# Cross attention: scores on two row tiles of 64 channels, and the last chunk's exponentials taken by ScalarE from PSUM

### What is the reference?

```python
    def _L0_xattn_ref(queries, keys, values, Wq, bq, Wk, bk, Wv, bv, Wo, bo):
        ...
        H, D = (N_HEADS, D_HEAD)          # 16, 16
        q = (queries @ Wq + bq).reshape(N, L, H, D)
        k = (keys @ Wk + bk).reshape(N, S, H, D)
        v = (values @ Wv + bv).reshape(N, S, H, D)
        sm = jnp.einsum('nlhd,nshd->nlhs', q, k) / math.sqrt(D)
        sm = jax.nn.softmax(sm, axis=1)
        attn = jnp.einsum('nlhs,nshd->nlhd', sm, v).reshape(N, L, H * D)
        return attn @ Wo + bo
    ...
    x = x + _L0_xattn_ref(_layernorm(x, axis=-1), ctx_1024, ctx_1024, ...)
```

### Which lines change?

Each half of 128 channels is split into two row tiles of 64 channels, 4 heads each: a score matmul contracts 64 partitions instead of 128, and the two row tiles write different banks. The masked queries hold 4 copies instead of 8, so GpSimd multiplies half as many elements. The factor 1/4 of the scores moves from the exponential into the queries (scale and scaled bias). VectorE's maximum is stored negated, and is added instead of subtracted. For the last chunk VectorE takes the maximum only: ScalarE reads the scores of each head from PSUM, with the negated maximum as bias, writes the exponentials to SBUF and accumulates their sum; it is ScalarE that then releases the half's banks.

```diff
--- before.py
+++ after.py
@@ -199,6 +199,7 @@
     c["ones"] = sb("ones", [P, P])
     c["head32"] = sb("head32", [P, 4])
     c["head16"] = sb("head16", [P, 8])
+    c["head16_half"] = sb("head16_half", [P, 4])
     c["before"] = sb("before", [P, P])
     c["first"] = sb("first", [P, NE])
     c["expert_row"] = sb("expert_row", [P, NE])
@@ -253,6 +254,7 @@
         for d in range(P // 4):
             self.select(c["hidden_bf"][:], ALU.not_equal, 0.0, -4 * d, -1, P, 1)
         self.band(c["head16"][:], 16, 8)
+        self.link(self.nc.gpsimd.tensor_tensor(c["head16_half"][:], c["head16"][:, 0:4], c["head16"][:, 4:8], ALU.add))
 
 
 def linear_attention(nc, rows, x_in, x_out, w, c):
@@ -595,6 +597,7 @@
 
     H, DH = 16, 16
     HC = H // DC
+    HB = HC // 2
     HS = H * S
     W4 = 4 * S
     with ExitStack() as own:
@@ -613,7 +616,8 @@
         xcT = sb("xcT", [P, DC, T + S])
         kT = sb("kT", [P, 2, DC, T])
         qb = sb("qb", [P, DC, S])
-        qm = sb("qm", [P, 2, DC, HC, S])
+        qm = sb("qm", [P, 2, DC, HB, S])
+        bq = sb("bq_scaled", [P, DC])
         vb = sb("vb", [TN, 2, TC, D])
         vm = sb("vm", [TN, TC, H // 2, 64])
         es = sb("es", [TN, TC, HS])
@@ -635,7 +639,7 @@
         s_done, max_done, sub_done = (two(m) for m in ("s_done", "max_done", "sub_done"))
         exp_done, sum_done, vn_done, av_done = (per_chunk(m) for m in ("exp_done", "sum_done", "vn_done", "av_done"))
         aT_done, o_done, xb_done, y_done = (sem(m) for m in ("aT_done", "o_done", "xb_done", "y_done"))
-        chain = sem("chain")
+        chain, bq_done = sem("chain"), sem("bq_done")
 
         def n(k, p):
             return 2 * k + p
@@ -696,18 +700,23 @@
                         scores = ps_s[0:TN, 2 * i:2 * i + 2, 0:W4].rearrange("t b (h n) -> t b h n", h=4)
                         top = mx[:, t, HC * i:HC * (i + 1)].rearrange("t (b h) -> t b h", b=2)
                         dve.wait_ge(s_done[i], TC * n(k, p) + t + 1)
-                        nc.vector.tensor_reduce(top, scores, AX.X, ALU.max).then_inc(max_done[i], 1)
+                        nc.vector.tensor_reduce(top, scores, AX.X, ALU.max, negate=True).then_inc(max_done[i], 1)
+                        if t == TC - 1:
+                            continue
                         dve.wait_ge(max_done[i], TC * n(k, p) + t + 1)
                         after(k, p, dve, av_done[t])
                         nc.vector.tensor_tensor(es[:, t, i * HC * S:(i + 1) * HC * S].rearrange("t (b h n) -> t b h n", b=2, h=4),
                                                 scores, top.unsqueeze(3).to_broadcast([TN, 2, 4, S]),
-                                                ALU.subtract).then_inc(sub_done[i], 1)
+                                                ALU.add).then_inc(sub_done[i], 1)
                 return fn
 
             def summed(t):
                 def fn(k, p):
                     ch.begin()
-                    dve.wait_ge(exp_done[t], n(k, p) + 1)
+                    if t < TC - 1:
+                        dve.wait_ge(exp_done[t], n(k, p) + 1)
+                    else:
+                        dve.wait_ge(sub_done[1], TC * n(k, p) + TC)
                     after(k, p, dve, vn_done[t])
                     if t < TC - 1:
                         ch.link(nc.vector.tensor_reduce(rs[:, t], es[:, t].rearrange("t (h n) -> t h n", h=H), AX.X, ALU.add))
@@ -770,9 +779,9 @@
                         if t > 0 or not (isinstance(k, int) and n(k, p) == 0):
                             pe.wait_ge(sub_done[i], TC * n(k, p) + t)
                         for h in range(2):
-                            last = nc.tensor.matmul(ps_s[0:TN, 2 * i + h, 0:W4], kT[:, p, i, t * TN:(t + 1) * TN],
-                                                    qm[:, p, i, 4 * h:4 * h + 4].rearrange("p h n -> p (h n)"),
-                                                    start=True, stop=True)
+                            r = slice(64 * h, 64 * (h + 1))
+                            last = nc.tensor.matmul(ps_s[0:TN, 2 * i + h, 0:W4], kT[r, p, i, t * TN:(t + 1) * TN],
+                                                    qm[r, p, i].rearrange("p h n -> p (h n)"), start=True, stop=True)
                         last.then_inc(s_done[i], 1)
                 return fn
 
@@ -805,21 +814,27 @@
         @block.scalar
         def _(act):
             act.wait_ge(weights, 16 * 8)
+            nc.scalar.activation(bq[:], bias["q"][:], ACT.Copy, scale=DH ** -0.5).then_inc(bq_done, 1)
+            act.wait_ge(bq_done, 1)
 
             def exps(t):
                 def fn(k, p):
                     for i in range(DC):
-                        half = es[:, t, i * HC * S:(i + 1) * HC * S]
-                        act.wait_ge(sub_done[i], TC * n(k, p) + t + 1)
                         if t < TC - 1:
-                            last = nc.scalar.activation(half, half, ACT.Exp, scale=DH ** -0.5)
+                            act.wait_ge(sub_done[i], TC * n(k, p) + t + 1)
+                            half = es[:, t, i * HC * S:(i + 1) * HC * S]
+                            last = nc.scalar.activation(half, half, ACT.Exp)
                             continue
+                        act.wait_ge(max_done[i], TC * n(k, p) + t + 1)
                         if i == 0:
                             after(k, p, act, sum_done[t])
+                            after(k, p, act, av_done[t])
                         for h in range(HC * i, HC * (i + 1)):
-                            head = es[:, t, h * S:(h + 1) * S]
-                            last = nc.scalar.activation(head, head, ACT.Exp, scale=DH ** -0.5, accum_out=es_sum[:, h:h + 1])
-                    last.then_inc(exp_done[t], 1)
+                            last = nc.scalar.activation(es[:, t, h * S:(h + 1) * S], ps_s[0:TN, h // 4, (h % 4) * S:(h % 4 + 1) * S],
+                                                        ACT.Exp, bias=mx[:, t, h:h + 1], accum_out=es_sum[:, h:h + 1])
+                        last.then_inc(sub_done[i], 1)
+                    if t < TC - 1:
+                        last.then_inc(exp_done[t], 1)
                 return fn
 
             def copy_a(k, p):
@@ -839,7 +854,7 @@
                 if not (isinstance(k, int) and n(k, p) == 0):
                     act.wait_ge(qm_done, DC * n(k, p))
                 for o, bank in enumerate((bank_c, bank_a)):
-                    last = nc.scalar.activation(qb[:, o], bank[:, T:T + S], ACT.Identity, bias=bias["q"][:, o:o + 1])
+                    last = nc.scalar.activation(qb[:, o], bank[:, T:T + S], ACT.Identity, bias=bq[:, o:o + 1], scale=DH ** -0.5)
                 last.then_inc(qb_done, 1)
                 if later(k):
                     act.wait_ge(s_done[1], TC * (n(k, p) - 1))
@@ -860,8 +875,8 @@
                 if later(k):
                     g.wait_ge(s_done[1], TC * (n(k, p) - 1))
                 for i in range(DC):
-                    nc.gpsimd.tensor_tensor(qm[:, p, i], qb[:, i].unsqueeze(1).to_broadcast([P, HC, S]),
-                                            c["head16"][:].unsqueeze(2).to_broadcast([P, HC, S]),
+                    nc.gpsimd.tensor_tensor(qm[:, p, i], qb[:, i].unsqueeze(1).to_broadcast([P, HB, S]),
+                                            c["head16_half"][:].unsqueeze(2).to_broadcast([P, HB, S]),
                                             ALU.mult).then_inc(qm_done, 1)
 
             def biased(k, p):
```

### What did one profiled run look like?

The page is one execution under the profiler, slowest core; times in us unless marked ns, Lnnn a source line. Parts: engine busy times, 40 slices in busy tenths (PEclk is TensorE's granted clock), DMA queues, the critical chain, the costliest instruction groups (busy, mean ns, idle before and its releaser), DMA issues. The chain is left out here.

```text
span 3624.3 us, 48436 instructions
## 1 busy us (share of the span) xinstructions
PE 2672.0 (74%) x15944; PEld 1901.9 (52%) x15944; DVE 2286.1 (63%) x4937; ACT 1245.6 (34%) x3247; POOL 766.2 (21%) x769
## 2 busy tenths in 40 slices
PE   5776899999976888706999992133332999999972
PEld 3554555555544555506999992122331566666651
DVE  5667788888877999830000003699987555555559
ACT  1222445455443444401222220244552333334430
POOL 2000223222223434341000005212210111111112
PEclk9998999999988989958999996555555999999995
DMA  2000000000013000051112114000001000000001
GB/s 61 1 0 18 25 23 22 24 26 22 22 41 129 19 15 18 24 157 44 55 58 82 59 56 106 25 1 1 0 0 37 21 18 17 17 17 17 17 10 41
DMA packets 117240, 121.81 MB, mean 34 GB/s; under 512 B 30620, under 2 KB 108387, under 8 KB 116116
## 3 DMA queue, kind: packets, MB, share of 16 engines
q1 hardware_dynamic: 111380, 107.74, 9.8%
q0 software_dynamic: 5760, 12.87, 1.2%
HBM read 81.86 MB, written 40.54 MB: 34 GB/s over the span
## 5 line engine op out<-in xcount | busy, mean ns | idle before, releaser
L1485 DVE COPY ex_y<-ex_ps_y 112x512 f32<-112x512 f32 x40 | 27.7, 692 | 568.3 <-PE ex_ps_y L1452 568.3
L773 PE MATMUL ca_scores<-ca_qm,ca_kT 128*125 128x448 f32 x768 | 319.4, 552 | 14.6 <-DVE ca_es L702 14.5
L1452 PE MATMUL ex_ps_y<-moe_w,ex_hT 128*112 128x256 f32 x1280 | 282.9, 379 | 0.0
L1442 PE MATMUL ex_ps_h<-ex_xT,moe_w 128*128 128x224 f32 x1280 | 251.3, 355 | 1.1 <-ACT ex_xT L1466 1.1
L1452 PEld LDWEIGHTS ex_ps_y<-moe_w,ex_hT 128*112 128x112 f32 x1280 | 223.3, 177 | 46.8
L1442 PEld LDWEIGHTS ex_ps_h<-ex_xT,moe_w 128*128 128x128 f32 x1280 | 244.2, 192 | 4.5 <-ACT ex_xT L1466 1.5
L1882 PE MATMUL gr_ps_q<-ident_bf,gr_qb 112*128 112x112 bf16 x64 | 8.9, 294 | 301.4 <-DVE gr_qb L1781 301.4
L699 DVE TENSOR_REDUCE ca_mx<-ca_scores 125x8 f32<-125x896 f32 x192 | 208.0, 1083 | 32.7 <-PE ca_scores L773 31.2
L1474 ACT ACTIVATE ex_hT<-ex_ps_h 128x448 f32<-128x448 f32 x160 | 87.1, 544 | 408.2 <-PE ex_ps_h L1442 408.2
L773 PEld LDWEIGHTS ca_scores<-ca_qm,ca_kT 128*125 128x125 f32 x768 | 136.8, 188 | 147.2 <-issue 138.1
L702 DVE TENSOR_TENSOR ca_es<-ca_scores,ca_mx 125x896 f32<-125x896 f32 x192 | 209.5, 1091 | 6.6
(11 more groups left out here) (433 smaller groups left out, 6277.8 us busy)
## 6 DMA issues: line engine op xcount, KB each, us to landing
moe_w<-L_ffn_moe_w SPq DMA_DIRECT2D x16, 1024.0 KB
ca_ct<-ctx SPq DMA_DIRECT2D x32, 375.0 KB
lc_ct<-ctx SPq DMA_DIRECT2D x32, 375.0 KB
expert_in<-ma_zeros SPq DMA_DIRECT2D x7, 1280.0 KB
ex_xr<-expert_in SPq DMA_DIRECT2D x40, 224.0 KB
expert_out<-ex_y SPq DMA_DIRECT2D x40, 224.0 KB
rows_a_x<-x SPq DMA_DIRECT2D x8, 448.0 KB
x<-rows_a_x SPq DMA_DIRECT2D x32, 112.0 KB
```

The lines of the kernel that those rows point to most:

```text
L773: last = nc.tensor.matmul(ps_s[0:TN, 2 * i + h, 0:W4], kT[:, p, i, t * TN:(t + 1) * TN], qm[:, p, i, 4 * h:4 * h + 4].rearrange("p h n -> ...
L1442: last = nc.tensor.matmul(ps_h[h][:, j * R2:(j + 1) * R2], w1s[:, p // PER, i, f * P:(f + 1) * P], xT[:, p % 2, i], start=i == 0, stop=i = ...
L1452: last = nc.tensor.matmul(ps_y[p % 2][0:S, b * D:(b + 1) * D], hT[:, p % 2, f, b * S:(b + 1) * S], w2s[:, p // PER, f], start=f == 0, stop ...
```

### How fast was the old version?

| | us |
|---|---|
| time, median of 3 runs (3613.2 to 3617.43) | 3613.85 |
| span of the profiled execution | 3624.3 |
| VectorE (DVE) busy | 2286.1 (63%) |
| TensorE (PE) busy | 2672.0 (74%) |
| ScalarE (ACT) busy | 1245.6 (34%) |
| GpSimd (POOL) busy | 766.2 (21%) |
| first to last score matmul of the cross attention | 378.6 to 1063.0 |

### Faster or slower?

New time over old: 1.0199, so slower.

| | before | after |
|---|---|---|
| time, median of 4 runs, us | 3613.65 (3613.2 to 3617.43) | 3687.49 (3678.92 to 3689.99) |
| ratio to before, 95% interval | 1 | 1.0199 (1.0185 to 1.0213) |
| span of the profiled execution, us | 3624.3 | 3686.5 |
| first to last score matmul, us | 378.6 to 1063.0: 684.4 | 376.4 to 1132.9: 756.5 |
| VectorE busy, us | 2286.1 | 2227.4 |

The kernel is 2.0% slower, 73.8 us. Nearly all of it lies in the cross attention: 756.5 - 684.4 = 72.1 us, 2.25 us for each of 32 batches, though VectorE works 58.7 us less. (The two profiled spans differ by 62.2 us only: outside the cross attention the profiled execution of the kernel after was 9.9 us shorter.)

A forecast was written before the change was run, and what follows sets the result against it. It took the loop over the four scores banks, waiting for ScalarE, as the bound: 0.5 us later a batch, some 0.2 back at the projection, net 0.25 x 32 = 8 us, so 3621 us, range 3595 to 3660.

The forecast's parts named there:

- slower 0.47: Whole kernel: the chance given to a slower time, against 0.31 for the same and 0.22 for faster.
- That the freed VectorE time becomes a wait for ScalarE: Cross attention: the nominal 70 us of VectorE subtractions removed turn into waiting; net 0.25 us a batch, 8 us in all.
- The second half free after 4.7 us (eight exponentials at 0.281 us, a half in 2.4 us): Last chunk's score banks: ScalarE frees one half after about 2.4 us, the second at 4.7 us.
- A half's scores in 0.8 us and 0.3 us of hand-offs: Next batch's first chunk: overlapping row tiles cut a half's scores from 1.64 to 0.8 us; second maximum starts at 5.8 us.
- If an exponential from PSUM takes only 0.2 us, 3592 us: Rival, last chunk: VectorE bounds the loop again, near 7.0 us; a batch gains 0.7 us; no separate chance given.
- If row tiles do not overlap, about 3660 us: Rival, score matmuls: a half keeps 1.64 us and the loop lengthens by 1.3 us; no separate chance given.
- The projection gets 0.2 us back, as scores are shorter: Cross attention: the projection, queued behind scores until 818.91 in the trace before, gets some 0.2 us back a batch.
- GpSimd's halved mask is off the path: Masked queries: GpSimd's halved work is not on the score-bank loop; no time was given for it.

### Why was the prediction wrong?

The prediction was 3621 us, some 8 us over before, in 3595 to 3660; measured were 3687 us. It leaned to the right side (slower 0.47), but the loss was 74 us.

**The main cause of the 2% is the slow release of the score banks by ScalarE, and about two thirds of the loss come through TensorE's clock, which falls in the wait that this makes.** The scores of 8 heads, a half, fill two of four PSUM banks, and the next scores need them back. VectorE used to free a half's banks with one subtraction of 1.09 us; now ScalarE frees them after eight exponentials, the first half 2.9 us and the second 5.7 us after the first half's maximum, and TensorE, VectorE and the next batch wait for it. With the exponentials taken back and the row tiles kept, the kernel took 3599 us, 88 us less than the changed one. With one exponential of 0.95 us per half in place of eight (shift and sums left out), it took 3561 us. With the late release kept and TensorE's waits filled with unneeded matmuls, it took 3639 us, 48 of the 74 us back.

- *That the freed VectorE time becomes a wait for ScalarE* was right. From the last chunk's first maximum to the next batch's last subtraction of the first chunk this chain takes 7.49 us in the trace before; forecast were 8.0, the changed kernel has 9.78. The step that failed is the size of this term: +0.5 forecast, +2.3 measured, 1.8 us missed a batch, in two places.
- *The second half free after 4.7 us (eight exponentials at 0.281 us, a half in 2.4 us)* was one mis-sized term: it was free after 5.7 us, 1.0 us of the 1.8 missed. The 0.281 us was read from exponentials in SBUF without a bias. With the negated maximum as bias they follow at 0.33 us, 0.8 us more for sixteen; the other 0.2 us lie in the last accumulated sum and the hand-off. Without the bias, the source still PSUM, they follow at 0.235 us and the kernel took 3653 us, 35 us less. The Trainium skill, page "ScalarE: Activation LUTs", section "What ACT_TABLE_LOAD costs", says that each per-partition pointer operand adds about 93 ns to an activation; the trace agrees with 0.33 - 0.235 = 0.095 us.
- *A half's scores in 0.8 us and 0.3 us of hand-offs* was the other. The assumption that row tiles overlap held: a chunk's scores (eight matmul records of the trace) took 1.77 us instead of 3.27. The Trainium skill, page "TensorE: Matmul & The Clock Gate", section "Part 3: Packing small matmuls — row/col tiling", says that matmuls on different tiles of the array can run at the same time; 1.77 against 3.27 us agrees. But the 0.8 us was worked out at the high clock, and the forecast did not ask what the wait that it had found itself does to the clock. TensorE idled 2.67 us for ScalarE; then the granted clock was 0.50, 1.2 of 2.4 GHz, and each half's scores took 1.86 us: 0.8 us of the 1.8 missed. With eight unneeded matmuls in the waits the clock of the stage was 1.00 instead of 0.86 (1.00 before the change), the scores took 1.02 us, and from the second half's release to its maximum were 1.06 us, about the 1.1 forecast. The two parts of the change meet here: the clock of the stage was 0.98 with the row tiles alone, 1.00 with the exponentials from PSUM alone, and 0.86 with both.
- In time: 48 of the 66 us between 3621 and 3687 came back with the clock; the other 18 are left at the full clock, where the later release of the second half (5.6 instead of 4.7 us) is the term that came out longer. That the clock was the larger error shows also without the bias: there the second half was free after 4.2 us, earlier than the 4.7 forecast, but its scores took 1.83 us, and the time was 3653 and not 3621 us.
- *If an exponential from PSUM takes only 0.2 us, 3592 us.* At 0.235 us, without the bias, the kernel took 3653 us: the chain was 8.3 us, not about 7.0, and 0.8 us of it are the second half's scores at half the clock (1.83 instead of 1.02 us).
- *If row tiles do not overlap, about 3660 us.* Row tiles do overlap, and the time went beyond this rival's by 27 us. With scores over 128 partitions again and the exponentials from PSUM kept, the kernel took 3682 us at a clock of 1.00: twice the matmul time, or half the clock, come to nearly the same.
- *The projection gets 0.2 us back, as scores are shorter* was right where the clock is high, and 0.4 us there: from the last subtraction to the values the trace before has 8.89 us, the row tiles alone 8.50. The changed kernel, at its changing clock, has 8.65 in one batch and 8.91 in the next.
- *GpSimd's halved mask is off the path*: no run tested it by itself. In the trace before, TensorE's scores waited for the mask once, 0.5 us.

What stays open: what makes the clock fall. The length of the wait alone does not settle it. With the exponentials from PSUM and scores over 128 partitions TensorE waits 1.56 and 1.01 us in each batch, and the clock is 1.00. With the maxima of the last chunk taken earlier it waits 1.75 us, and the clock is 0.97; with ScalarE's copy of the transposed context moved ahead as well it waits 1.76 us, and the clock is 0.92. That the clock was the loss in this last kernel is shown by the same kernel with the wait filled, 3555 instead of 3600 us.

### What carries over to other kernels?

Work moved from a busy engine to an idle one is worth its time only if the new owner gives back the buffer as fast: count the chain from the buffer's last reader to its next writer, not the engine's total. Price the moved instruction in its new form, operands included, and give the engine that was relieved something to do in the new wait: with the last chunk's maxima and scores taken earlier the changed kernel went from 3687 to 3589 us. And look at what the new wait does to TensorE's clock: with the wait filled by matmuls that nobody uses, and ScalarE's copy of the transposed context moved ahead of its exponentials, the time was 3555 us, 1.6% under the kernel before.

### What did the runs show of the hardware that was not expected?

- A wait of TensorE of 2.67 us, recurring each batch of 23.4 us, was followed by stretches at half the clock; the average granted clock of the stage was 0.86, and 1.00 with the waits filled. A shorter wait did not end this: without the bias TensorE waited at most 2.1 us at a time, and the clock was 0.87. Unneeded matmuls paid 48, 45 and 18 us in three kernels.
- A bias read per partition costs an activation of 112 columns 0.095 us (0.33 against 0.235 us apart); reading PSUM instead of SBUF costs it nothing that shows (0.235 us from PSUM without a bias, 0.28 us in SBUF).
- Two row tiles of 64 partitions halve fp32 score matmuls almost fully: 1.77 against 3.27 us for a chunk's scores, eight records of 448 columns.
